# Codes and norm coefficients on GpSimd in the first stage, a later weight split in the cross layer, and evenly cut means

### What does this kernel compute?

```python
# 1: gated graph layer, 4 hops over 21250 sorted edges (src, dst)
x1 = ln(x) @ W1 + b1                      # 1024 -> 512
gnn = x1
for k in range(4):
    alpha = tanh(gnn[col] @ Wi[k] + gnn[row] @ Wj[k] + bg[k])
    gnn = gnn + segment_sum(norm[:, None] * alpha * gnn[row], col)
x = x + concat([x1, gnn], 1)
# 2: dense layer plus one of four low-rank experts
x = x + ln(x) @ W.T + sum_r(ret_r * (ln(x) @ Wd_r.T) @ Wu_r.T)
# 3: two sage layers ("cross layer")
h = relu(n @ W_self0 + mean(n) @ W_neigh0 + b0)        # n = ln(x); mean over in-edges
x = x + h @ W_self1 + mean(h) @ W_neigh1 + b1
# 4: eight experts, each takes the 313 nodes with its highest softmax score
x = x.at[sel].add(gate * (gelu(tok @ w1 + eb1) @ w2 + eb2))
```

### Which lines change?

- First stage: the 25 shifted-code operations go from ScalarE to GpSimd. Of the norm coefficients, batches 1 to 3 go from VectorE to GpSimd; VectorE keeps statistics and aggregates, and those of tiles 2 and 3 move ahead of the first one-hots.
- The inverse root's first guess takes one operation in place of two (in all layers).
- Third layer: the split of `wn0` waits for all ten tiles of own products instead of three. Means go in chunks of 384, 384 and 512 columns, of which the last leaves out the 30 dead columns except in each group's first matmul; all neighbour tiles but the first wait for all chunks.
- Tail of the fourth layer's scoring: fillers 8 and 16 in place of 18, and another order of the last tiles' work on ScalarE and VectorE.

The core of the diff:

```diff
@@ -87,7 +88,7 @@
 STEP = 3
 CUTS = 2 ** STEP - 1
 BITS = 30
-LINKS = 14
+LINKS = 13
 CW = WIN + 2
 assert NT * CW < 2048 and TP == 128 and NWIN > 2 * NT
 WINDOWS = tuple(range(2 * t, 2 * t + 2) if t < 5 else range(3 * t - 5, 3 * t - 2) for t in range(NT))
@@ -547,8 +548,7 @@
             ve, z, z2 = lnv[:, 0, :], lnv[:, 3, :], lnv[:, 4, :]
             step.link(v.tensor_scalar(ve, mv[:, :, 1], EPS, None, ALU.add))
 
-            step.link(v.tensor_scalar(z.bitcast(I32), ve.bitcast(I32), 1, None, ALU.logical_shift_right))
-            step.link(v.tensor_scalar(z.bitcast(I32), z.bitcast(I32), -1.0, float(0x5F3759DF), ALU.mult, ALU.add))
+            step.link(v.tensor_scalar(z.bitcast(I32), ve.bitcast(I32), -0.5, float(0x5F3759DF), ALU.mult, ALU.add))
             c_ = 1.0
             for _ in range(3):
                 if single:
@@ -708,10 +708,40 @@
                 for t in range(t0, t1):
                     g.tensor_scalar(gp2[:, 0, t, :], gn[:, t, :], dis16[:, t:t + 1], None, ALU.mult).then_inc(s_ghi, 1)
 
-            ln_a(0), ln_a(1)
+            def codes(w):
+                if w == 0:
+                    g.wait_ge(s_lohi, 1)
+                if w >= 2:
+                    g.wait_ge(s_win, w - 1)
+                g.tensor_scalar(code[:, w % 2, :], key[:], winbase[0:EP, w:w + 1], None, ALU.add).then_inc(s_code, 1)
+
+            def coefficients(n):
+                t0, t1 = BATCHES[n]
+                g.wait_ge(s_agg, n)
+                ve, scale, shift, z, z2 = (lnv_a[:, n_, t0:t1] for n_ in range(5))
+                link(g.tensor_scalar(ve, mv_a[:, t0:t1, 1], EPS, 1.0, ALU.add, ALU.mult))
+                link(g.tensor_scalar(z.bitcast(I32), ve.bitcast(I32), -0.5, float(0x5F3759DF), ALU.mult, ALU.add))
+                c_ = 1.0
+                for _ in range(3):
+                    link(g.tensor_tensor(z2, z, z, ALU.mult))
+                    link(g.tensor_tensor(z2, z2, ve, ALU.mult))
+                    link(g.tensor_scalar(z2, z2, -3.0 * c_ * c_, 1.0, ALU.add, ALU.mult))
+                    link(g.tensor_tensor(z, z2, z, ALU.mult))
+                    c_ *= -2.0 * c_ * c_
+                link(g.tensor_scalar(z2, z, -SA / c_, 1.0, ALU.mult, ALU.mult))
+                g.tensor_scalar(scale, z, SA / c_, 1.0, ALU.mult, ALU.mult)
+                g.tensor_tensor(shift, mv_a[:, t0:t1, 0], z2, ALU.mult).then_inc(A.aff, 1)
+
+            ln_a(0), ln_a(1), codes(0), codes(1), coefficients(1)
             for t in range(NT):
-                if t + 2 < NT:
-                    ln_a(t + 2)
+                for w in WINDOWS[t]:
+                    if w + 2 < NWIN:
+                        codes(w + 2)
+                    if w == WINDOWS[t][0]:
+                        if t + 2 < NT:
+                            ln_a(t + 2)
+                        if t in (1, 4):
+                            coefficients(2 if t == 1 else 3)
                 if t == 8:
                     g.wait_ge(s_dis, 2)
                     first_features(0, 5)
@@ -763,9 +793,8 @@
                 low_ws0(KT // 2 - 1, j)
                 uses[j] += KT // 2
             g.wait_ge(B.mm, NT)
-            g.wait_ge(C.mm, 3)
+            g.wait_ge(C.mm, NT)
             whole(a["wn0"], wa, s_wn0)
-            g.wait_ge(C.mm, NT)
             whole(a["ws1"], wb, s_ws1)
             g.wait_ge(N[0].mm, NT)
             g.wait_ge(S1.mm, 2)
@@ -1291,23 +1320,24 @@
 
             def means(l):
 
-                for c in range(3):
-                    w_ = min(CC, NP - CC * c)
+                for c, (t0, t1) in enumerate(MEANS):
                     with pe.Fori(0, KT // 2) as r:
                         for j in range(2):
                             f = 2 * r + j
                             pe.wait_ge(s_M_m, KT * (3 * l + c) + f + 1)
                             for s_ in range(NT):
                                 for part in range(2):
-                                    ins = pe.matmul(ps[:, 6 + j, 0:w_], nm[:, part, s_, bass.ds(f * P, P)],
-                                                    adj[:, s_, CC * c:CC * c + w_], start=(s_ == 0 and part == 0),
-                                                    stop=(s_ == NT - 1 and part == 1))
+                                    first = s_ == 0 and part == 0
+                                    n = (t1 * TP if first else min(t1 * TP, NODES)) - t0 * TP
+                                    ins = pe.matmul(ps[:, 6 + j, 0:n], nm[:, part, s_, bass.ds(f * P, P)],
+                                                    adj[:, s_, t0 * TP:t0 * TP + n], start=first,
+                                                    stop=(s_ == NT - 1 and part == 1), skip_group_check=True)
                             ins.then_inc(s_M_mm, 1)
 
             def neighbours(l, i, j):
                 t = 2 * i + j
                 pe.wait_ge(N[l].out, t + 1)
-                pe.wait_ge(s_M_lo, KT * (3 * l + 2) + 2 + 2 * i)
+                pe.wait_ge(s_M_lo, KT * (3 * l + 2 + (not isinstance(t, int) or t > 0)) + 2)
                 pe.sem_inc(s_tick, 1)
                 wide(lambda part, k: tile_of(tb[:, part, k], t), wa, 2 + 2 * j).then_inc(N[l].mm, 1)
 
@@ -1358,8 +1388,10 @@
             def tail():
                 last = NT // 2 - 1
                 neighbours(1, last, 1), route(last - 1, 1)
-                turn_d(last, 0), route(last, 0)
-                filler(18)
+                turn_d(last, 0)
+                filler(8)
+                route(last, 0)
+                filler(16)
                 turn_d(last, 1), route(last, 1)
                 filler(10)
 
@@ -1498,7 +1530,6 @@
                 at = slo[:, bass.ds(first, GC)]
                 if w >= 2:
                     s.wait_ge(s_win, w - 1)
-                s.activation(code[:, j, :], key[:], ACT.Identity, bias=winbase[0:EP, w:w + 1]).then_inc(s_code, 1)
                 if w >= 1:
                     s.wait_ge(s_ohs, w)
                 for c in range(GC):
@@ -1623,14 +1654,13 @@
             staged_on(lambda a_, b_, _: s.Fori(a_, b_), none, tr_c, ln_c, none)
 
             def means(l):
-                for c in range(3):
-                    nt = min(4, NT - 4 * c)
+                for c, (t0, t1) in enumerate(MEANS):
                     with s.Fori(0, KT // 2) as r:
                         for j in range(2):
                             f = 2 * r + j
                             s.wait_ge(s_M_m, KT * (3 * l + c) + f + 3)
-                            s.activation(tile_of(tb[:, 0, :, 4 * c:4 * c + nt, :], f)[:, :, 0:TP],
-                                         cx[:, j, 0:nt * TP].rearrange("p (t n) -> p t n", n=TP), ACT.Copy).then_inc(s_M_hi, 1)
+                            s.activation(tile_of(tb[:, 0, :, t0:t1, :], f)[:, :, 0:TP],
+                                         cx[:, j, 0:(t1 - t0) * TP].rearrange("p (t n) -> p t n", n=TP), ACT.Copy).then_inc(s_M_hi, 1)
 
             def relu(i, j):
                 t = 2 * i + j
@@ -1668,8 +1698,9 @@
                 last = NT // 2 - 1
                 evac_d(last, 0), evac_d(last, 0, 1)
                 ln_d(last, 1)
-                route(last - 1, 1), route(last, 0)
-                evac_d(last, 1), route(last, 1)
+                route(last - 1, 1)
+                evac_d(last, 1)
+                route(last, 0), route(last, 1)
 
             chained(lambda a_, b_, _: s.Fori(a_, b_), [
                 (ln_d, 0),
@@ -1788,12 +1819,15 @@
                         ins = v.bn_stats(bstat_a[:, t, c, :], xt[:, t, c * 512:(c + 1) * 512])
                 link(ins)
 
+            def aggregates(n):
+                v.sem_inc(s_tick, 1)
+                for t in range(*BATCHES[n]):
+                    ins = v.bn_aggr(mv_a[:, t, :], bstat_a[:, t])
+                return ins
+
             def coefficients(n):
                 t0, t1 = BATCHES[n]
-                v.sem_inc(s_tick, 1)
-                for t in range(t0, t1):
-                    ins = v.bn_aggr(mv_a[:, t, :], bstat_a[:, t])
-                link(ins)
+                link(aggregates(n))
                 ln_coefficients(v, step, A, mv_a[:, t0:t1, :], lnv_a[:, :, t0:t1])
 
             def w1_low(c):
@@ -1921,7 +1955,9 @@
 
             v.sem_inc(s_gev, 5), v.sem_inc(s_hm, 2), v.sem_inc(s_hhi, 2), v.sem_inc(s_hlo, 2)
             edges(), stats(0, 2), coefficients(0), ranges()
-            low_a(0), w1_low(0), w1_low(1), turned(0), w1_low(2), w1_low(3), low_a(1), split_v1(), one_hots(0), one_hots(1)
+            low_a(0), w1_low(0), w1_low(1), turned(0), w1_low(2), w1_low(3), low_a(1)
+            stats(2, 4), aggregates(1).then_inc(s_agg, 1)
+            split_v1(), one_hots(0), one_hots(1)
             v.wait_ge(s_small, 64)
             for t in range(NT):
                 if t == 7:
@@ -1932,13 +1968,13 @@
                 if t + 1 < NT:
                     turned(t + 1)
                 if t == 0:
-                    stats(2, 4), coefficients(1)
+                    stats(4, 6)
                 if t == 1:
```

(24 more changed lines are left out.)

### Where does the old version spend its time?

How to read it: one execution, slowest core, us unless ns; L and a number is a source line. 1 busy time by engine, 2 the same in 40 slices (tenths; PEclk the granted TensorE clock), 3 DMA queues, 4 the chain that set the end, 5 groups by cost and what they waited for, 6 DMA issues and landing times.

```text
span 1605.8 us, 30041 instructions
## 1 busy us (share of the span) xinstructions
PE 1509.0 (94%) x9125; PEld 805.5 (50%) x9125; DVE 926.4 (58%) x2125; ACT 593.2 (37%) x815; POOL 346.8 (22%) x299
## 2 busy tenths in 40 slices
PE   6887899999999999989999999999999979999996
PEld 5443344545445545444455454444544536667664
DVE  6886888586978888452332232223346575565552
ACT  3676745473624653211111231001112124465541
POOL 3213012112201110180620001800012201332222
PEclk9898899999999999999999999999999998999999
DMA  6000000000144343340400112530034345778763
GB/s 249 21 21 17 12 27 27 1 25 22 70 151 136 116 151 125 118 144 40 143 15 22 44 53 79 183 117 2 0 107 157 118 163 174 223 219 246 211 146 47
DMA packets 55686, 158.19 MB, mean 99 GB/s; under 512 B 6980, under 2 KB 8467, under 8 KB 55608
## 3 DMA queue, kind: packets, MB, share of 16 engines
q1 hardware_dynamic: 43704, 115.57, 20.3%
q0 software_dynamic: 11904, 41.62, 10.5%
HBM read 115.39 MB, written 41.78 MB: 98 GB/s over the span
## 4 chain that ended last, share of the span: by engine, by line
PE 74%; DVE 11%; issue 9%; ACT 3%; POOL 1%; DVEq 1%; DMA 1%; ACTq 0%; SPq 0%; POOLq 0%
PE ps L1231 26%; PE ps L1302 11%; PE ps L1452 8%; PE ps L1436 6%; PE ps L1137 3%; PE ps L1139 3%; PE ps L1138 3%; PE ps L1061 3%; PE ps L585 2%; PE ps L1091 1%; DVE hm L1879 1%; DVE bstat L539 1%; PE ps L1424 1%; PE ps L1223 1%; ACT th L1525 1%
## 5 line engine op out<-in xcount | busy, mean ns | idle before, releaser
L1231 PE MATMUL ps<-wa,tb 128*128 128x512 f16 x960 | 210.1, 379 | 3.6 <-DVEq L2236 1.6
L1302 PE MATMUL ps<-adj,nm 128*128 128x512 f16 (+1 forms) x960 | 178.8, 345 | 2.9 <-DVEq L2210 1.6
L1137 PE MATMUL ps<-gp,hop 128*128 (+1 forms) x400 | 152.8, 382 | 7.2 <-issue 3.7
L1138 PE MATMUL ps<-gp,hop 128*128 (+1 forms) x400 | 152.6, 382 | 0.0
L1139 PE MATMUL ps<-gp,hop 128*128 (+1 forms) x400 | 152.6, 382 | 0.0
L1231 PEld LDWEIGHTS ps<-wa,tb 128*128 (+1 forms) x960 | 92.9, 98 | 113.1 <-issue 4.1
L1302 PEld LDWEIGHTS ps<-adj,nm 128*128 x960 | 93.4, 97 | 88.6 <-issue 4.4
L1452 PE MATMUL ps<-wa,hT 128*105 128x512 f16 x576 | 126.8, 379 | 1.7 <-issue 1.7
L1632 ACT ACTIVATE tb<-cx 128x512 f32 (+1 forms) x48 | 26.8, 558 | 268.5 <-DVE cx L2200 268.5
L1231 PE MATMUL ps<-wb,hop 128*128 128x512 f16 x480 | 108.8, 388 | 0.0
L1231 PE MATMUL ps<-wa,hop 128*128 128x512 f16 x480 | 105.3, 379 | 2.7 <-DVEq L2137 2.7
(11 more groups left out here) (373 smaller groups left out, 2399.6 us busy)
## 6 DMA issues: line engine op xcount, KB each, us to landing
w_st<-in_ew SPq DMA_DIRECT2D x16, 2048.0 KB, 10.7
self_d<-cr SPq DMA_DIRECT2D x20, 512.0 KB, 2.9
cr<-self_d SPq DMA_DIRECT2D x20, 512.0 KB, 4.1
stage<-in_wn POOLq DMA_DIRECT2D x16, 512.0 KB, 4.0
x_d<-cr SPq DMA_DIRECT2D x10, 512.0 KB, 4.5
cx<-x_d SPq DMA_DIRECT2D x10, 512.0 KB, 4.2
cr<-x_d SPq DMA_DIRECT2D x10, 512.0 KB, 4.4
out<-cr SPq DMA_DIRECT2D x10, 512.0 KB, 2.7
```

What stands on the lines that cost most here:

```text
L1137: pe.matmul(acc, wh, gh, start=(s_ == 0), stop=False, skip_group_check=True)
L1138: pe.matmul(acc, wh, gl, start=False, stop=False, skip_group_check=True)
L1231: ins = pe.matmul(ps[:, b + c, :], lhs(part, k), w[:, w_, k, c * 512:(c + 1) * 512], start=(k == 0 and part == 0 and w_ == 0), stop=(last ...
L1302: ins = pe.matmul(ps[:, 6 + j, 0:w_], nm[:, part, s_, bass.ds(f * P, P)], adj[:, s_, CC * c:CC * c + w_], start=(s_ == 0 and part == 0), s ...
```

### How fast was the old version?

| | |
|---|---|
| median of 3 runs | 1605.76 us |
| the profiled execution: time / span | 1607.47 / 1605.8 us |
| mean granted TensorE clock | 0.978 |
| TensorE matmuls busy | 1509.0 us (94%) |
| VectorE busy | 926.4 us (58%) |
| ScalarE busy | 593.2 us (37%) |
| GpSimd busy | 346.8 us (22%) |
| ScalarE's codes (L1501), from 30 to 200 us | 24 x 431 ns = 10.3 us |
| VectorE's destination one-hots (L1847), the same stretch | 63.5 us |

### Faster or slower?

Change in run time: -1.3%.

The kernel after took 1585.23 us (median of 4 runs, 1580.34 to 1586.16) beside 1604.65 us (1602.56 to 1606.79) for the kernel before: ratio 0.9873, 95% interval 0.9848 to 0.9898. That is 19.4 us less, against a forecast of 1587 us and 19 us less. The profiled execution of after has a span of 1583.0 us and a mean granted clock of 0.982. The 1604.65 us are the median of four executions, the three of the 1605.76 us given ahead and one more.

What follows compares the result with a forecast made beforehand. TensorE, 94% busy, was taken to set the time nearly everywhere, so gains come only where it waits or streams less. Terms 6 + 8 + 4 + 1 = 19 us gave 1587 us, range 1576 to 1598.

Steps and rivals of the forecast that it cites:

- The late weight split: Third layer's own products: moving GpSimd's split behind them returns 4 of 4.8 us idle and about 4 of clock, 8 us.
- three windows of 20 us: Third layer's own products: TensorE had 15.21 us of work in 20, then ran at granted clocks 0.83 and 0.91.
- It cost nothing later: Third layer's means: the split runs under them, where there is slack; both weights should still be ready in time.
- The evenly cut means: Third layer's means: streaming 1251.5 instead of 1280 columns, 320 times, saves 3.9 us.
- time follows columns: Means' matmuls: each priced by its columns at 219 ns per 512, giving 3.9 us.
- The first stage: First stage: TensorE waits 24.1 us for one-hot work on VectorE and ScalarE; a third comes back, about 6 us.
- this queue: First stage: GpSimd's queue now puts the last code behind five feature operations of 1.66 us.
- The tail and the shorter chain: Last stage: the reordered tail and one shorter norm chain give about 1 us.
- The strongest way to the other side: Slow GpSimd coefficients delay codes, 1 us in each of 25 windows; delayed weights stall first cross tiles: 1612 us; slower 0.04.

### Why was the prediction right, and where only its sum was?

The forecast, 1587 us with a gain of 19 us, met the measured 1585.23 us and 19.4 us. The direction and the largest term were right. That the total fits this well is luck: the weight split and the means gave more than forecast, the first stage gave nothing that the time shows, and the errors cancelled.

**The late weight split, forecast 8 us: right, and the main cause.** In the third layer's own products, GpSimd's split of the weight `wn0` into high and low parts had held up VectorE's norm, for which TensorE waits before each tile's transposes. With the wait of that split alone moved behind the own products the kernel took 1594.84 us beside 1604.56 us, 9.7 us less, about half of the whole. The steps of the forecast held: TensorE's waits for the norm's low part fell from 8.7 to 0.7 us in the whole change, and two products that had run at a lowered clock (12.61 and 12.10 us) took 10.53 us each. The own products' stretch fell from 129.2 to 117.7 us; three other traces with the old split have 127.5 to 127.6 us, so that 9.8 us of this are the split's and the rest is before's execution. The forecast took 4 us of idle time and 4 us of clock from three windows of 20 us. Idle time fell by 8.0 us, since a wait of 2.4 us behind the first of 5.7 was missed, and the two slow products give 3.65 us of clock in before's trace.

The mechanism is GpSimd's arithmetic, not its loads: with the loads left at the old time and only the arithmetic moved, the kernel still took 1596.13 us. VectorE operations of 0.16 us that met a GpSimd operation of 1.04 or 2.12 us lasted until it ended, and a chain of thirteen such operations lies between a tile's statistics and its norm. The Trainium skill, in SBUF — State Buffer, section "SBUF: two separate sides", says that VectorE and GpSimd share a pair of ports under an exclusive lock: a GpSimd operation, or a VectorE operation with two inputs in SBUF or in a two-port mode, holds it for the whole instruction, and the other is blocked. The trace agrees: 0.16 us became 0.97 and 2.08 us for operations with two inputs, ending with the GpSimd operation each time. One with a single input became 1.06 us; whether it ran in a two-port mode no run shows.

**It cost nothing later**, as forecast: the split now runs under the means, where VectorE waits for TensorE anyway. With the split alone moved, the first means took 92.3 us against 91.8.

**The evenly cut means, forecast 3.9 us: the step "time follows columns" failed.** The two stages of means fell by 4.9 and 5.1 us. The forecast priced every matmul at 219 ns per 512 columns. Measured spacings: 216 ns at 512 columns (8.63 us per 40) and 162.5 ns at 384. But in the old third chunk, once its first 40 or so matmuls are past, 142 ns on average at 256 columns and again 142 ns when the dead columns were left out (226). There, by the traces, TensorE's queue set the pace (no run changed it): a register operation ahead of each weight load came at best every 124 ns, with one gap of 0.59 us in each turn of the loop, whatever the width. Leaving out the dead columns with the old cuts gained nothing (1604.21 against 1604.56 us); the new cuts have no chunk under 384, and there the queue kept ahead. The old chunk's 160 matmuls took 129.5 ns each where their columns are worth 109, 3.2 us in all; with the 1.95 us of dead columns that is 5.2 us a stage, near the 4.9 and 5.1 measured. With cuts and trimming alone the kernel took 1598.21 us beside 1604.56, 6.4 us less (interval 3.0 to 8.8), and the profiled stages 10.0 us less; that gap is not explained.

The Trainium skill, in TensorE: Matmul & The Clock Gate, section "Back-to-back issue gap", gives N / 2.4 + 2.5 ns for an isolated matmul of N columns, about 131 ns a matmul at 512 columns in a sustained stream of weight loads and matmuls, and says that at small N the weight loads add to the formula. The trace agrees with the formula in such a stream: 216 ns at 512, 162.5 at 384, and 109 at 256 while TensorE has matmuls in hand. It does not show 131 ns at 512, and the 142 ns at 256 columns are not the weight loads' own time: with the same loads the matmuls had come every 109 ns.

**The first stage, forecast 6 us: it came, and was lost again.** The forecast expected a third of 24.1 us of TensorE's waits back and called that 6 us; a third is 8. With the first stage's part alone the kernel took 1605.79 us beside 1604.38 us, ratio 1.0009 (0.9998 to 1.0019). By the last but one window 6.2 us had been gained (170.2 against 176.4 us), at the first hop 1.5 us were left, and in the median nothing. TensorE's waits for one-hots had fallen from 24.1 to 19.8 us, but its wait before the hops rose from 0.8 to 4.3 us. For codes now gate GpSimd's queue, so that its five feature operations (8.56 us) began at 161.6 us in place of 142.9. They ran beside VectorE's last one-hots and low features (4.45 and 4.75 us against 2.17 and 3.40), and so delayed `bcur`, the coefficients that 20 small matmuls broadcast before the hops. TensorE waited 4.3 us and then ran at a lowered clock. The forecast had named this queue, but only for the last code; the damage was to VectorE and the broadcast. With the features spread among the codes, the changed kernel took 1577.72 us, 7.5 us less. VectorE's one-hots also took longer in all, 67.3 us busy against 61.6 from 30 to 200 us (the 63.5 us given ahead count two overlapping forms).

**The tail and the shorter chain, forecast 1 us:** the tail's stretch fell by 1.4 us in the trace; neither was run alone.

**The strongest way to the other side did not come.** The forecast feared that GpSimd's slow operations would make codes late in most windows and that the delayed weights would stall the next products. GpSimd's codes are slower than ScalarE's (877 ns each in the changed kernel, 431 before), but they start as soon as a window ends, and VectorE waited for them 4.9 us in all, against 4.6 us for ScalarE's. The stretch of neighbours' products is as long as before (216.8 us to the end of the second layer's own products).

The parts run alone sum to 9.7 + 6.4 - 1.4 = 14.7 us of 19.4; with their intervals this leaves room for the tail's 1.4 us and for the part of the cuts that their own run did not show, and no more can be said from medians.

### What carries over to other kernels?

Work on GpSimd is not free because TensorE is the bottleneck: look for VectorE operations that last much longer than their like, and see whether they end with a GpSimd operation; put the GpSimd work where VectorE waits for someone else. When operations join an in-order queue, list what stands behind each new wait in that queue: here one group of old operations, moved 19 us later by the waits of new ones, ate 4.7 of 6.2 us. Price matmuls by the measured spacing of their own shape in their own loop before cutting a row of 1250 into 512, 512 and a rest.

### What was not expected of the hardware?

- Matmuls with a fresh weight tile each came every 216 ns at 512 columns, 204 ns at 482 (816.01 - 811.93 = 4.08 us per 20) and 162.5 ns at 384, all at full granted clock. At 256 and 226 columns the first 40 or so came every 109 and 97 ns, the rest every 142 ns on average at both widths: most at 124 ns, with one gap of 0.59 us in each turn of the loop. In TensorE's queue the register operations ahead of the weight loads (46 ns each) also come 124 ns apart behind a turn of the loop at 384, 482 and 512 columns, where the matmuls last longer and hide it. A loop without them was not run.
- Around a wait of 4.3 us on TensorE at the turn into the hops, the granted clock from 170 to 180 us was 0.66 in the changed kernel, and 20 small matmuls behind the wait took 4.63 us; with the first stage's part alone, behind the same wait, it was 0.83 and 3.69 us. Behind a wait of 1.9 us the same stretch had 1.00 and they took 2.50 us. In these three traces the longer wait cost more than its own length.
